# Blocks of 256 rows, a row list in place of copied rows, resident expert weights, TensorE transposes and scores put ahead of values in a fused attention and expert-layer kernel

**Profile.** One profiled execution on the slowest core, in us unless ns is written; L12 is line 12 of the kernel. 1 busy time (PEld: TensorE's weight loads), 2 busy tenths in 40 slices (PEclk: granted clock), 3 DMA queues, 4 the chain that ended last, 5 costly groups with the idle time before them and its releaser, 6 DMA issues.

```text
span 4328.0 us, 55777 instructions; the slowest of 8 cores (4292.8 to 4328.0 us)
## 1 busy us (share of the span) xinstructions
PE 3914.1 (90%) x20642; PEld 1944.3 (45%) x20642; DVE 1298.7 (30%) x1610; ACT 1876.8 (43%) x2211; POOL 469.8 (11%) x531
## 2 busy tenths in 40 slices
PE   1228999999999984999999999999999999999978
PEld 1213444444444431555555555555555555555523
DVE  4426777777777661000000000000000000000046
ACT  5605888888888883222222222222222222222223
POOL 1025000000000000101101110110111010010033
PEclk9969999999999997999999999999999999999989
DMA  9998999999999999766766766776676676667389
GB/s 199 196 296 204 115 116 115 116 117 115 113 117 112 116 113 178 247 230 214 247 220 222 233 229 221 233 238 222 219 248 217 229 235 226 223 227 241 124 255 316
DMA packets 306852, 849.53 MB, mean 196 GB/s; under 512 B 136545, under 2 KB 152929, under 8 KB 276834
## 3 DMA queue, kind: packets, MB, share of 16 engines
q0 software_dynamic: 125360, 705.68, 66.5%
q1 hardware_dynamic: 181234, 140.29, 13.2%
HBM read 863.47 MB, written 232.26 MB: 253 GB/s over the span
## 4 chain that ended last, share of the span: by engine, by line
PE 57%; another core or an unknown queue 28%; DMA 6%; issue 3%; POOL 2%; DVE 1%; ACT 1%; SPq 1%; DVEq 0%; POOLq 0%; ACTq 0%
PE psH L660 28%; PE psO L675 28%; DMA cxT<-ctx_scr 1%; PE psS L704 1%; DMA xt<-x 1%; DMA w_scr<-w 1%; DMA xn_scr<-xh 1%; DMA W1r<-w_scr,idxw 1%; DMA xo<-x 1%; DMA xnT<-xh 1%; POOL w_scr L448 1%; POOL w_scr L443 1%; POOL xs_scr L432 0%; ACT xnf L743 0%
## 5 line engine op out<-in xcount | busy, mean ns | idle before, releaser
L771 ACT ACTIVATE hb<-psH,bt 128x384 bf16<-128x384 f32 x928 | 539.3, 581 | 1903.5 <-PE psH L660 1903.5
L660 PE MATMUL psH<-xsT,W1r 128*128 128x384 bf16 x7424 | 1226.7, 326 | 52.3 <-DMA W1r<-w_scr,idxw 52.3
L755 ACT ACTIVATE exp<-psS,cst 128x1024 bf16<-128x1024 f32 x1024 | 1139.2, 1114 | 292.4 <-PE psS L612 270.1
L675 PE MATMUL psO<-W2r,hb 128*128 128x512 bf16 x5568 | 1220.5, 379 | 0.0
L660 PEld LDWEIGHTS psH<-xsT,W1r 128*128 128x128 bf16 x7424 | 726.6, 98 | 546.0 <-issue 55.3
L675 PEld LDWEIGHTS psO<-W2r,hb 128*128 128x128 bf16 x5568 | 544.8, 98 | 644.7
L1011 DVE TENSOR_TENSOR ysb<-psO,bt 128x1024 bf16<-128x1024 f32 x87 | 106.6, 1225 | 2352.6 <-PE psO L675 2352.6
L626 PE MATMUL psA<-exp,vaug 128*128 128x512 bf16 x2048 | 608.5, 378 | 41.6 <-ACT exp L755 27.5
L612 PE MATMUL psS<-Qbuf,Kbuf 128*128 128x512 bf16 x2048 | 609.3, 379 | 3.5 <-issue 3.5
L992 DVE RECIPROCAL rec<-psA 64x256 f32<-64x256 f32 x256 | 437.1, 1733 | 109.6 <-PE psA L626 105.5
L612 PEld LDWEIGHTS psS<-Qbuf,Kbuf 128*128 128x128 bf16 x2048 | 198.5, 97 | 247.4 <-issue 8.2
(11 more groups left out here) (115 smaller groups left out, 1456.8 us busy)
## 6 DMA issues: line engine op xcount, KB each, us to landing
w_scr<-w POOLq DMA_DIRECT2D x64, 2048.0 KB, 159.3
xs_scr<-zrow SPq DMA_DIRECT2D x1, 22272.0 KB, 72.0
ys_scr<-ysb SPq DMA_DIRECT2D x29, 768.0 KB
xt<-x POOLq DMA_DIRECT2D x32, 512.0 KB, 8.0
xo<-x SPq DMA_DIRECT2D x32, 512.0 KB
out<-ot SPq DMA_DIRECT2D x32, 512.0 KB
xn_scr<-xh SPq DMA_DIRECT2D x32, 256.0 KB, 4.7
stg<-xn_scr POOLq DMA_DIRECT2D x32, 256.0 KB
```

The source lines that it names most:

```text
L660: mm = pe.matmul(psH[n % NPH][:, 0:BLK], W1r[c % 3][:, dt * 1024 + ft * 128: dt * 1024 + (ft + 1) * 128], xsT[k % 2][:, dt * BLK:(dt + 1) ...
L675: mm = pe.matmul(psO[rt][:, half * 512:(half + 1) * 512], hb[c % 3][:, ft * BLK + rt * 128: ft * BLK + (rt + 1) * 128], W2r[c % 3][:, ft * ...
L755: act.activation(exp_sb[n % 3][:], psS_[n % 2][:], AF.Exp, bias=cst[:, 1:2]).then_inc(a_exp, 1)
L771: act.activation(hb[c % 3][:, ft * BLK:(ft + 1) * BLK], psH[n % NPH][:, 0:BLK], AF.Relu, bias=bt[k % 2][:, f:f + 1]).then_inc(a_h, 1)
```

**Old kernel.**

- time, median of 3 runs (range): 4329.63 us (4327.79 to 4925.6)
- profiled execution: its own time / span of the slowest core: 4329.54 / 4328.0 us
- spans of the eight cores: 4292.8 to 4328.0 us
- busy: TensorE / weight loads / ScalarE / VectorE / GpSimd: 90% / 45% / 43% / 30% / 11%
- queues, MB: software / hardware: 705.68 / 140.29

**Reference program.**

```python
def layer(x):                                   # x: (16, 2048, 1024) f32
    xn = layernorm(x)
    # attention, 16 heads of 64, with a relative-position term
    q, k, vv = heads(xn @ Wq.T), heads(xn @ Wk.T), heads(xn @ Wv.T)
    scores = einsum('bhid,bhjd->bhij', q, k) + einsum('bhid,ijd->bhij', q, R)
    scores = scores + einsum('hd,bhjd->bhj', u, k)[:, :, None, :]
    scores = scores + einsum('hd,ijd->hij', v, R)[None]
    s = merge(softmax(scores) @ vv) @ Wo.T + bo
    # expert layer: 8 experts, the best 2 of each token, 1024 -> 4096 -> 1024
    w, sel = top_k(xn @ Wg, 2);  w = softmax(w)
    out_e = relu(xn @ W1[e] + b1[e]) @ W2[e] + b2[e]
    f = sum over the 2 picked experts of w * out_e
    return x + s * silu(f)
```

**Patch.** The block is 256 rows instead of 384, so `NBLK = (2 * T + NE * (BLK - 1)) // BLK` is 39 instead of 29. A list of token numbers (`tok_scr`, four bytes a row) takes the place of the copied rows; the expert layer gathers rows of `xn_scr` by it and transposes them from SBUF. The four chunks of W1 and of W2 have a buffer each, and a block whose expert is that of the block before gets indices past the bound, so that its fetch moves nothing. The transposed copy of the normalized tokens is made by TensorE and copied out by VectorE. The loads of x go to the hardware queue, with four buffers. In attention the scores of unit n + 2 are issued ahead of the values of unit n.

```diff
-BLK = 384
+BLK = 256
 ...
 # GpSimd, after the routing
-            def stage(g):
-                gp.wait_ge(d_xn[g % 3], 16 * (g // 3 + 1))
-                if g >= 4:
-                    gp.wait_ge(d_sc[g % 4], 32 * (g // 4))
-                gp.dma_start(out=stg[g % 4][:], in_=xn_hbm[g * 128:(g + 1) * 128, :]).then_inc(d_stg[g % 4], 16)
 ...
             for g in range(NTT):
-                gp.wait_ge(d_stg[g % 4], 16 * (g // 4 + 1))
-                gp.indirect_dma_start(out=xs_hbm, out_offset=bass.IndirectOffsetOnAxis(ap=pos1[:, g:g + 1], axis=0),
-                                      in_=stg[g % 4][:], in_offset=None).then_inc(d_sc[g % 4], 16)
+                gp.indirect_dma_start(out=tok_hbm, out_offset=bass.IndirectOffsetOnAxis(ap=pos1[:, g:g + 1], axis=0),
+                                      in_=tokid[:, g:g + 1], in_offset=None).then_inc(d_sc, 16)
 ...
+            def x_gather(k):
+                if k >= 2:
+                    gp.wait_ge(d_xsT[k % 2], 32 * (k // 2))
+                for r in range(RT):
+                    gp.indirect_dma_start(out=xg[k % 2][:, r * D:(r + 1) * D], out_offset=None, in_=xn_hbm,
+                                          in_offset=bass.IndirectOffsetOnAxis(ap=idxt[:, RT * k + r:RT * k + r + 1], axis=0),
+                                          ).then_inc(d_xg[k % 2], 16)
+            wlim = gp.to_reg(NE * 4 * 128 - 1)
             def w1_gather(c):
 ...
+                if k >= 1:
+                    gp.wait_ge(t_f, 8 * (c - 3))
+                gp.indirect_dma_start(out=W1r[fq][:], out_offset=None, in_=w1_hbm,
                                       in_offset=bass.IndirectOffsetOnAxis(ap=idxw[:, c:c + 1], axis=0),
-                                      ).then_inc(d_w1[c % 3], 16)
+                                      bounds_check=wlim, oob_is_err=False).then_inc(d_w1[fq], 16)
 ...
+            x_gather(0)
             w1_gather(0)
             w1_gather(1)
-            w2_gather(0)
+            x_gather(1)
             for c in range(2, NCH):
                 w1_gather(c)
-                w2_gather(c - 1)
+                w2_gather(c - 2)
+                if c % 4 == 3 and c // 4 + 2 < NBLK:
+                    x_gather(c // 4 + 2)
+            w2_gather(NCH - 2)
 # SyncE, gate stage and expert layer
             for g in range(NTT):
                 sp.wait_ge(a_xh, g + 1)
-                sp.dma_start_transpose(out=xnT3[:, :, g * 128:(g + 1) * 128], in_=xh[g % 3][:]).then_inc(d_hiT[g % 3], 16)
                 sp.dma_start(out=xn_hbm[g * 128:(g + 1) * 128, :], in_=xh[g % 3][:]).then_inc(d_xn[g % 3], 16)
+                if g + 4 < NTT:
+                    x_load(g + 4)
 ...
-            sp.dma_start(out=xs_hbm.rearrange("(r p) d -> p r d", p=128),
-                         in_=zrow.ap().unsqueeze(1).to_broadcast([128, XROWS // 128, D])).then_inc(d_fill, 16)
 ...
             def xs_load(k):
+                sp.wait_ge(d_xg[k % 2], 32 * (k // 2 + 1))
                 if k >= 2:
                     sp.wait_ge(t_f, 32 * (k - 1))
-                sp.dma_start_transpose(out=xsT[k % 2].ap().rearrange("p (dt t) -> p dt t", dt=NDT),
-                                       in_=xs_hbm[k * BLK:(k + 1) * BLK, :]).then_inc(d_xsT[k % 2], 16)
+                for r in range(RT):
+                    sp.dma_start_transpose(
+                        out=xsT[k % 2].ap().rearrange("p (dt t) -> p dt t", dt=NDT)[:, :, r * 128:(r + 1) * 128],
+                        in_=xg[k % 2][:, r * D:(r + 1) * D]).then_inc(d_xsT[k % 2], 16)
 # TensorE, gate stage and attention
+            def hi_transpose(g):
 ...
+                for dt in range(NDT):
+                    tr = pe.transpose(psX[g % 2][:, dt * 128:(dt + 1) * 128], xh[g % 3][:, dt * 128:(dt + 1) * 128], ident[:])
 ...
                     n = U * UPU + r
-                    attend(n)
                     if n + 2 < NUNIT:
                         scores(n + 2)
+                    attend(n)
                     while nxt is not None and spent < target(U + 1, r):
                         spent += next(nxt)
 # VectorE, routing: blocks of the same expert as the one before
+            v.tensor_tensor(r_same[:, 1:NBLK], r_es2[:, 1:NBLK], r_es2[:, 0:NBLK - 1], ALU.is_equal).then_inc(v_self, 1)
 ...
+            v.scalar_tensor_tensor(r_esg[:], r_same[:], 2.0 * NE, r_es2[:], ALU.mult, ALU.add)
```

More of the change, by code:

```diff
@@ L89, in build @@
     ltri_d = dram("ltri", (128, 128), BF16, "ExternalInput")
+    tokid_d = dram("tokid", (128, NTT), U32, "ExternalInput")
     rtab_d = dram("rtab", (128, C_END), F32, "ExternalInput")
@@ L101, in build @@
     ctx_hbm = dram("ctx_scr", (D, T), BF16, "Internal")
-    xs_hbm = dram("xs_scr", (XROWS, D), BF16, "Internal")
+    tok_hbm = dram("tok_scr", (XROWS, 1), U32, "Internal")
     ys_hbm = dram("ys_scr", (XROWS, D), BF16, "Internal")
@@ L115, in build @@
         d_wvbf = sem("d_wvbf")
-        d_x = [sem(f"d_x{i}") for i in range(3)]
+        d_x = [sem(f"d_x{i}") for i in range(4)]
         d_xn = [sem(f"d_xn{i}") for i in range(3)]
-        d_hiT = [sem(f"d_hiT{i}") for i in range(3)]
         d_wv = [sem("d_wv0"), sem("d_wv1")]
         d_ctx = [sem("d_ctx0"), sem("d_ctx1")]
-        d_stg = [sem(f"d_stg{i}") for i in range(4)]
         d_fill = sem("d_fill")
-        d_sc = [sem(f"d_sc{i}") for i in range(4)]
+        d_sc = sem("d_sc")
+        d_tok = sem("d_tok")
+        d_xg = [sem("d_xg0"), sem("d_xg1")]
         d_cv = [sem(f"d_cv{i}") for i in range(8)]
         d_bt = [sem("d_bt0"), sem("d_bt1")]
-        d_w1 = [sem(f"d_w1_{i}") for i in range(3)]
-        d_w2 = [sem(f"d_w2_{i}") for i in range(3)]
+        d_w1 = [sem(f"d_w1_{i}") for i in range(4)]
+        d_w2 = [sem(f"d_w2_{i}") for i in range(4)]
         d_xsT = [sem("d_xsT0"), sem("d_xsT1")]
@@ L149, in build @@
         t_lo = sem("t_lo")
+        t_hi = sem("t_hi")
+        v_hi = sem("v_hi")
         a_lo = sem("a_lo")
@@ L189, in build @@
         idxb = sb("idxb", (128, NBLK), U32)
+        idxt = sb("idxt", (128, XROWS // 128), U32)
         es2 = contextlib.ExitStack()
@@ L200, in build @@
             wvq = [sb2(f"wvq{i}", (128, NDT * 256), BF16) for i in range(2)]
-            stg = [sb2(f"stg{i}", (128, D), BF16) for i in range(4)]
-            zrow = sb2("zrow", (128, D), BF16)
+            ztok = sb2("ztok", (128, XROWS // 128), U32)
+            tokid = sb2("tokid_s", (128, NTT), U32)
             ucol = sb2("ucol_s", (128, HP), F32)
@@ L215, in build @@
                 sbp = sb_in(esP1)
-                xt = [sbp(f"xt{i}", (128, D), F32) for i in range(3)]
+                xt = [sbp(f"xt{i}", (128, D), F32) for i in range(4)]
                 xnf = [sbp(f"xnf{i}", (128, D), F32) for i in range(2)]
@@ L243, in build @@
                 r_es2 = sbp("r_es2", (128, NBLK), F32)
+                r_same = sbp("r_same", (128, NBLK), F32)
+                r_esg = sbp("r_esg", (128, NBLK), F32)
             Qbuf = [[sb2(f"Qbuf{u}_{i}", (128, S), BF16) for i in range(2)] for u in range(2)]
@@ L255, in build @@
             psL = [psS_[i].ap().bitcast(BF16)[:, 0:D] for i in range(2)]
+            psX = [psS_[i].ap().bitcast(BF16)[:, D:2 * D] for i in range(2)]
             psG = psA_[0][:, 0:NTT * 16]
@@ L261, in build @@
             sb3 = sb_in(es3)
-            W1r = [sb3(f"W1r{i}", (128, 8 * 1024), BF16) for i in range(3)]
-            W2r = [sb3(f"W2r{i}", (128, 8 * 1024), BF16) for i in range(3)]
+            W1r = [sb3(f"W1r{i}", (128, 8 * 1024), BF16) for i in range(4)]
+            W2r = [sb3(f"W2r{i}", (128, 8 * 1024), BF16) for i in range(4)]
+            xg = [sb3(f"xg{i}", (128, RT * D), BF16) for i in range(2)]
             xsT = [sb3(f"xsT{i}", (128, NDT * BLK), BF16) for i in range(2)]
@@ L287, in build @@
             psS = [es4.enter_context(nc.psum_tensor(f"psS{i}", [128, D], F32)) for i in range(4)]
-        N_CST_SP = 7 * 16
+        N_CST_SP = 8 * 16
         N_CST_GP = 8 * 16
@@ L302, in _, with x_load @@
                          in_=wg_d.rearrange("(dt p) e -> p dt e", p=128)).then_inc(d_cst_sp, 16)
-            xnT3 = xnT.ap().rearrange("p (dt t) -> p dt t", dt=NDT)
+            sp.dma_start(out=tokid[:], in_=tokid_d).then_inc(d_cst_sp, 16)
+            def x_load(g):
+                if g >= 4:
+                    sp.wait_ge(a_xnf, g - 3)
+                sp.dma_start(out=xt[g % 4][:], in_=x_d[g * 128:(g + 1) * 128, :]).then_inc(d_x[g % 4], 16)
+            for g in range(4):
+                x_load(g)
             for g in range(NTT):
                 sp.wait_ge(a_xh, g + 1)
-                sp.dma_start_transpose(out=xnT3[:, :, g * 128:(g + 1) * 128], in_=xh[g % 3][:]).then_inc(d_hiT[g % 3], 16)
                 sp.dma_start(out=xn_hbm[g * 128:(g + 1) * 128, :], in_=xh[g % 3][:]).then_inc(d_xn[g % 3], 16)
+                if g + 4 < NTT:
+                    x_load(g + 4)
+            sp.wait_ge(v_cst, 1)
+            sp.dma_start(out=tok_hbm.rearrange("(p r) o -> p (r o)", p=128), in_=ztok[:]).then_inc(d_fill, 16)
```

(105 more changed lines are left out.)

6 lines of the change are left out of this document (3 added, 3 removed).

**Estimate beforehand.** TensorE streaming bounds the expert layer, and the transfer-bound weight conversion rules before it. 4330 less 244 (fewer rows) less 130 (earlier conversion) plus 30 (given back) makes 3986 us, range 3900 to 4090.

**After the run.** Run time went down by 4.4%.

The changed kernel took 4138.43 us, median of 4 runs (4130.29 to 4141.75). Its ratio to the kernel before is 0.9558, 95% interval 0.9534 to 0.9581: faster by 4.4%, where 7.9% were forecast.

A forecast was written before the change was run, and what follows sets the result against it.

The forecast's parts named there:

- fewer rows on an engine that hardly pauses: Expert layer: TensorE streams without gaps, so going from 11136 rows to 9984 saves about 244 us.
- The predicted 2203 us of passes: Expert layer: 9984 first-layer passes take about 1110 us and 4992 second-layer passes 1093 us, 2203 us in sum.
- The 244 us to be saved: Expert layer: passes fall from 2447 us to 2203 us, so about 244 us go.
- skipped fetches only relieve transfers that weren't the limit: Expert layer: apart from short waits at expert changes, skipping repeated weight fetches relieves only transfers that do not limit; no gain counted.
- the weight conversion would end about 130 us earlier: Before the expert layer: without the 89.4 us zero-fill wait and with a sooner gate, conversion starts and ends about 130 us earlier.
- attention nearly as much: Attention, beside the weight conversion: it moves forward nearly as far as the conversion's 130 us.
- 45 to 50: Gate loop, ahead of the conversion: without transposes on the crowded transfer engines it ends some 45 to 50 us sooner, an estimate.
- an unchanged length: Weight conversion: some 1280 us of transfer-bound work keeps its length and only starts and ends earlier.
- 64 us of GpSimd's time: GpSimd ahead of the conversion: scattering token numbers still costs 64 issues of about 1 us each.
- the order of scores and values brings next to nothing: Attention: reordered score and value matmuls act only there, beside the ruling conversion, so they bring next to nothing.
- The 30 us that the prediction gave back: Expert layer: about 30 us lost to token gather, two transposes, first block's 16 MB of weights and waits at expert changes.
- The danger that the prediction named: Expert layer: weight loads hold 256-column passes at 162 ns, adding 510 us, ending near 4495 us; chance of slower 0.04.

**Why the prediction was right in direction and too high in size.**

**The main cause of the gain is what was forecast: fewer rows on an engine that hardly pauses.** The expert layer went from 2409 to 2215 us on the slowest core and from 2410 to 2170 on core 0, because TensorE streams 9984 rows in place of 11136; core 0 had no idle time between 1730 and 3860 us, the slowest 34 us between 1760 and 3850 us, where experts change. With blocks of 384 rows again and everything else of the change kept, the ratio to the kernel before was 1.0076 (0.9983 to 1.0168), and 0.9463 (0.9407 to 0.9519) for the changed kernel on the same chip: the gain was gone. The predicted 2203 us of passes lie between the two cores' figures; a first-layer pass took 112 ns, as forecast. The 244 us to be saved were counted from 2447 us of passes before, but those overlap and the layer took 2409; so the slowest core saved 194 us and core 0 saved 240.

**That skipped fetches only relieve transfers that weren't the limit was wrong for blocks of 256 rows.** They were not the limit before, at 229 GB/s and a busy share of 0.68, but that share was no headroom. When every block of 256 rows fetched its weights, the kernel took 5253 us: transfers on the slowest core stayed near 220 GB/s at a share of 0.92 to 0.95, and TensorE waited. The forecast time did not suffer, since the changed kernel skips them. Small blocks pay only because a repeated expert fetches nothing: 463 MB moved in place of 983.

**That the weight conversion would end about 130 us earlier, and attention nearly as much, was the step that failed.** GpSimd fetches the first weights of the expert layer when both are done, and that fetch moved from 1674 us to 1664 us on the slowest core (to 1603 us on core 5). Three things took the rest:
- The conversion was issued 110 to 113 us earlier, not 130 (the gate, which routes the tokens ahead of it, was done 33 us sooner on the slowest core, 184.0 against 216.8 us, not 45 to 50). On core 5, where it ended last before and after, it ended 72 us earlier, so it ran some 40 us longer, where an unchanged length was forecast. No run isolates why. An estimate from the bytes that core 5 moved: against the 115 GB/s or so of before, some 24 us are lost from 280 to 320 us, as the copies set in (1.9 MB moved), and some 12 us from 600 to 800 us, while the list is read (108 GB/s).
- Attention on one die (four of the eight cores) began hardly earlier. The prediction treated the 64 scatters of token numbers as 64 us of GpSimd's time and nothing else; while they ran, VectorE answered TensorE up to 23 us late, and the first scores came at 322 to 331 us there (328 to 333 before), against 253 to 280 on the other die, 62 to 113 us earlier than before. There a wait of 57 to 64 us for a load of weights, which every core had before its first scores, was gone. With the scatters spread out the first scores came at 254 to 281 us on both dies, so the delay goes with the burst; by what mechanism is open.
- The read of the new row list, which the prediction left out, held a store of attention's results and so all of attention for 60 to 68 us. With the list read in six parts the wait was gone.

The two stalls do not account for the time by themselves. Without the list stall the ratio to the kernel before stayed at 0.9487 (0.9415 to 0.9558), and with the scatters spread as well at 0.9569 (0.9546 to 0.9593), because the conversion then ended last, at 1659 and 1678 us on core 3. In the second of these the scatters themselves slowed the conversion, and both ran on a chip where the kernel before took 4372 us, not 4328 to 4330; what the kernel would gain with both stalls gone and the conversion left alone is not shown. Attention and conversion end close together, and shortening one exposes the other.

**That the order of scores and values brings next to nothing was wrong.** The change issues the scores of a later unit ahead of the values of this one. With values first again attention took 25 to 47 us longer, core by core, than with scores first on the same chip, and where attention ended last the expert layer began 29 to 41 us later. Its worth in total time is only probable: a single run with values first took 4185 us, against about 4140 us for the changed kernel on another chip. In the changed kernel this gain gave back more than half of what the list stall had cost: attention took 1321 to 1330 us from first to last score, against 1297 to 1308 before. Begun hardly earlier on the slower die, it ended its last score there 17 to 27 us later than before.

**The 30 us that the prediction gave back** for the feeding of the first block and the waits where experts change were too little on the slowest core: the first pass came 51 us after the first fetch in place of 35, and the layer took 46 us longer than on core 0, which had no gaps.

In sum, slowest core against slowest core: first fetch about 11 us earlier, its distance to the first pass 15 us longer, the layer 194 us shorter, the last stage 10 us shorter (209 to 199 us), together 199 us of span.

The danger that the prediction named, that weight loads hold passes of 256 columns at 162 ns, did not come: they took 112 ns, with weight loads of 98 ns under them.

**What to carry to other kernels.**

A stage that begins when two others are done moves only when both end earlier: look in the waits for what is second to last, and price that too. A transfer share below 1 need not be headroom: here 0.68 was 229 GB/s, and 0.92 to 0.95 was 220. Small lists can cost by pieces more than by bytes (39 KB in 9984 pieces took 232 us to land where stores of 512 KB took 15): put them where nothing stands behind them in the queue, and not between large copies.

**What the runs showed of the hardware.**

- A list of 9984 pieces of 4 bytes (39 KB) took 232 us to land beside a conversion that kept the transfer engines at a share of 1.0; stores of 512 KB took 15 us there, in the median.
- Scatters of 4-byte pieces between large copies went with 81 GB/s at a share of 1.06; without them the same core moved 108 to 110 GB/s at a share of 1.02 to 1.03.
- When all eight cores fetched their weights for every block, cores 1, 3, 5 and 7 moved 216 to 227 GB/s at a share of 0.92 to 0.96, and cores 0, 2, 4 and 6 moved 240 to 281 at 0.86 to 0.91; at 229 GB/s in the kernel before the share read 0.68.
- During a burst of 64 indirect scatters by GpSimd (203.7 to 282.1 us), VectorE took up finished results of TensorE late: the longest such wait of a core was 13 to 23 us on one die and 3 to 12 us on the other. In the first result the slower die was that of cores 0 to 3; in the five other profiles with the burst it was that of cores 4 to 7, with first scores at 324 to 342 us. In the kernel before, 64 scatters of whole rows with loads between them went with such waits of at most 10.5 us.
